# A relation layer's edge list in groups of two tiles instead of four, with four sum banks in turn

**Profiler page.** How to read it: one execution, slowest core, us unless ns; L and a number is a source line. 1 busy time by engine, 2 the same in 40 slices (tenths; PEclk the granted TensorE clock), 3 DMA queues, 4 the chain that set the end, 5 groups by cost and what they waited for, 6 DMA issues and landing times. The chain is left out here.

```text
span 2866.0 us, 37598 instructions
## 1 busy us (share of the span) xinstructions
PE 2459.3 (86%) x13188; PEld 1901.4 (66%) x13188; DVE 1609.1 (56%) x2632; ACT 1027.0 (36%) x2039; POOL 1175.2 (41%) x1101
## 2 busy tenths in 40 slices
PE   2575666528899799799999999999999999989999
PEld 2464555403354478677888888888888777778887
DVE  7997999876722188434100144444445777767421
ACT  0332555434544464421211234433443544432310
POOL 0686777420173177000577633333333666600000
PEclk8687888757899989899999999999999999999999
DMA  3003555443344413342222265555554666655124
GB/s 103 1 29 88 149 147 147 88 112 124 107 129 126 124 38 82 122 161 93 93 96 78 81 184 173 162 183 171 170 174 146 193 180 217 194 203 205 34 88 131
DMA packets 203728, 367.26 MB, mean 128 GB/s; under 512 B 40347, under 2 KB 101522, under 8 KB 203414
## 3 DMA queue, kind: packets, MB, share of 16 engines
q1 hardware_dynamic: 147392, 223.46, 23.5%
q0 software_dynamic: 55072, 138.94, 18.3%
q10 hardware_dynamic: 1078, 2.47, 0.4%
HBM read 267.06 MB, written 96.18 MB: 127 GB/s over the span
## 5 line engine op out<-in xcount | busy, mean ns | idle before, releaser
L1915 PE MATMUL bank<-r_w_hi,r_hT_hi 128*128 128x512 f32 x1600 | 633.1, 396 | 7.2 <-PE bank L1917 5.5
L1917 PE MATMUL bank<-r_w_hi,r_hT_lo 128*128 128x512 f32 x1600 | 625.2, 391 | 0.0
L1916 PE MATMUL bank<-r_w_lo,r_hT_hi 128*128 128x512 f32 x1600 | 624.5, 390 | 0.0
L1659 POOL DMA_INDIRECT r_got<-t_y,r_meta x392 | 386.6, 986 | 474.9 <-PE bank L1886 352.2
L1788 DVE SCALAR_TENSOR_TENSOR r_got<-r_got,r_weigh,r_g_hi 128x512 fp32r<-128x512 f32 x392 | 274.8, 748 | 241.1 <-ACT r_g_hi L1694 240.4
L1915 PEld LDWEIGHTS bank<-r_w_hi,r_hT_hi 128*128 128x128 f32 x1600 | 301.5, 188 | 78.1 <-issue 12.6
L1917 PEld LDWEIGHTS bank<-r_w_hi,r_hT_lo 128*128 128x128 f32 x1600 | 301.4, 188 | 64.4
L1916 PEld LDWEIGHTS bank<-r_w_lo,r_hT_hi 128*128 128x128 f32 x1600 | 301.9, 189 | 60.0
L1297 POOL DMA_INDIRECT t_list<-rec,cell x160 | 216.4, 1352 | 299.5 <-issue 201.2
L1744 DVE TENSOR_TENSOR r_w_lo<-r_stage,r_w_hi 128x512 fp32r<-128x512 f32 x160 | 108.3, 692 | 390.7 <-ACT r_w_hi L1677 390.0
L1694 ACT ACTIVATE r_g_hi<-r_got,r_weigh 128x512 fp32r<-128x512 f32 x392 | 264.7, 718 | 146.2 <-DMA r_got<-t_y,r_meta 123.1
(11 more groups left out here) (397 smaller groups left out, 4373.1 us busy)
## 6 DMA issues: line engine op xcount, KB each, us to landing
t_y<-r_y SPq DMA_DIRECT2D x160, 256.0 KB
r_stage<-in_L_gnn_weight_dram SPq DMA_DIRECT2D x128, 256.0 KB
t_tiles<-u_pairs SPq DMA_DIRECT2D x52, 320.0 KB, 2.7
a_c_in<-t_tiles SPq DMA_DIRECT2D x128, 130.0 KB
m_xrq<-t_xr SPq DMA_DIRECT2D x208, 64.0 KB
t_x<-x SPq DMA_DIRECT2D x20, 512.0 KB, 5.0
t_counts<-a_c_out SPq DMA_DIRECT2D x64, 100.0 KB
q_p<-t_counts SPq DMA_DIRECT2D x10, 640.0 KB
```

Source lines behind the costliest of these rows:

```text
L1659: pool.indirect_dma_start(out=got[:, slot, :].bitcast(F32), out_offset=None, in_=t[f"y{f}"][:, :], in_offset=bass.IndirectOffsetOnAxis(ap= ...
L1915: nc.tensor.matmul(ps[s % 4][:, :], hT_hi[:, k, rows], w_hi[:, k, :], start=(k == 0), stop=False)
L1916: nc.tensor.matmul(ps[s % 4][:, :], hT_hi[:, k, rows], w_lo[:, k, :], start=False, stop=False)
L1917: last = nc.tensor.matmul(ps[s % 4][:, :], hT_lo[:, k, rows], w_hi[:, k, :], start=False, stop=(k == KD - 1))
```

**Old kernel.**

| what | value |
|---|---|
| time, median of 3 | 2855.3 us (2854.44 to 2858.38) |
| the profiled execution's own time | 2867.83 us |
| its span | 2866.0 us |
| TensorE matmuls busy | 2459.3 us (86%) |
| VectorE busy | 1609.1 us (56%) |
| ScalarE busy | 1027.0 us (36%) |
| GpSimd busy | 1175.2 us (41%) |
| the relation phase's products, first to last | 1182.8 to 2507.2 us |

**Task.**

```python
msgs = x[src]
out = x @ root + bias
for r in range(weight.shape[0]):          # 8 relations
    mask = (edge_type == r).astype(x.dtype)
    sums = segment_sum(msgs * mask[:, None], dst, num_segments=n)
    cnt = segment_sum(mask, dst, num_segments=n)
    mean = sums / maximum(cnt, 1.0)[:, None]
    out = out + mean @ weight[r]
u = out
z = concatenate([u, x], axis=1) @ w_gate + b_gate
h = tanh(u) * z + x * (1.0 - z)
```

**Change tried.** The group becomes two tiles (QT = 2), so that the list has 88 groups and 176 tiles. Four banks (4 to 7) and four pairs of places for gathered rows are used in turn, where there were two banks and two quads of places: eight places as before. A slot has three spots for sums instead of two (after k = 2, after k = 5 and at its end), and five groups are counted in a slot instead of three, with four buffers. Each group still has one one-hot instruction and one add into x. A small helper table of the list's construction becomes 16 bits wide.

```diff
@@ -38,7 +38,7 @@
 AL = 320
 PUTS_A1 = 72
 BF16 = mybir.dt.bfloat16
-QT = 4
+QT = 2
 QE = QT * P
 NQ = (E + NT * (QE - 1)) // QE
 LT = NQ * QT
...
@@ -289,7 +289,7 @@
         dst_f, blk = sb("dst_f", [P, EC]), sb("blk", [P, EC])
         rquads, rquads16, rbq = sb("rquads", [P, 1]), sb("rquads16", [P, 1], F16), sb("rbq", [P, NQ])
         rfirst, rbase = sb("rfirst", [P, NT]), sb("rbase", [P, NT])
-        over = sb("over", [P, NQ, NT])
+        over = sb("over", [P, NQ, NT], F16)
         cell_i = sb("cell_i", [P, 2, EC], I32)
 
         s_x = [sem(f"x_in{i}") for i in range(NT)]
...
@@ -1549,7 +1549,8 @@
         WN = 2 * R + 4
         RS = 2 * R * NT
         SLOTS = WN * NT
-        WS, YB, GB, CB, HB = 4, 3, 2 * QT, 2, 6
+        WS, YB, CB, HB, PR, XS, CP = 4, 3, 4, 6, 4, 3, 5
+        GB = PR * QT
         weight, root, gate = a["L2_gnn_weight"], a["L2_gnn_root"], a["L2_gnn_w_gate"]
 
         def matrix(w):
...
@@ -1560,9 +1561,9 @@
 
         C0, W0 = NT, 3 * NT
         FIRST = [R * NT + 3, 2 * R * NT + 3]
-        spots = [[2 * s + x for s in range(FIRST[f], (R * NT * (f + 2) if f == 0 else SLOTS)) if 1 <= s % NT < NT - 1 for x in range(2)] for f in range(2)]
-
-        def quads_at(spot):
+        spots = [[XS * s + x for s in range(FIRST[f], (R * NT * (f + 2) if f == 0 else SLOTS)) if 1 <= s % NT < NT - 1 for x in range(XS)] for f in range(2)]
+
+        def pairs_at(spot):
 
             return [f * NQ + i for f in range(2) for i in range(NQ) if spots[f][i * len(spots[f]) // NQ] == spot]
...
@@ -1572,7 +1573,7 @@
         y = sb("y", [P, YB, HALF])
         got = sb("got", [P, GB, HALF], F32R)
         g_hi = sb("g_hi", [P, HB, HALF], F32R)
-        one_hot = sb("one_hot", [P, 2, QE], F32R)
+        one_hot = sb("one_hot", [P, PR, QE], F32R)
         early = sb("early", [P, CB * QE], F16)
         oh, bias = early[:, :].rearrange("p (u e) -> p u e", e=QE), early[:, :].bitcast(F32)
         oht = sb("oht", [P, CB, QT * R], F16)
...
@@ -1653,9 +1654,9 @@
                 for i in range(NQ):
                     n = f * NQ + i
                     for j in range(QT):
-                        slot = (n % 2) * QT + j
-                        if n >= 2:
-                            pool.wait_ge(s_agg, (n - 2) * QT + j + 1)
+                        slot = (n % PR) * QT + j
+                        if n >= PR:
+                            pool.wait_ge(s_agg, (n - PR) * QT + j + 1)
                         pool.indirect_dma_start(out=got[:, slot, :].bitcast(F32), out_offset=None, in_=t[f"y{f}"][:, :],
                                                 in_offset=bass.IndirectOffsetOnAxis(ap=meta[:, i * QT + j, 0:1], axis=0)).then_inc(s_got[slot], 16)
...
@@ -1684,8 +1685,8 @@
 
             def part(n):
                 for j in range(QT):
-                    slot, e = (n % 2) * QT + j, (n % NQ) * QT + j
-                    act.wait_ge(s_got[slot], 16 * (n // 2 + 1))
+                    slot, e = (n % PR) * QT + j, (n % NQ) * QT + j
+                    act.wait_ge(s_got[slot], 16 * (n // PR + 1))
                     before = n * QT + j - HB
                     if before >= 0:
                         act.wait_ge(s_agg, before + 1)
...
@@ -1776,14 +1777,14 @@
 
             def agg_one_hot(n):
                 i = n % NQ
-                if n >= 2:
-                    dve.wait_ge(s_agg, (n - 1) * QT)
-                nc.vector.tensor_tensor(one_hot[:, n % 2, :].rearrange("p (t d) -> p t d", d=P), along[:, :].unsqueeze(1).to_broadcast([P, QT, P]),
+                if n >= PR:
+                    dve.wait_ge(s_agg, (n - PR + 1) * QT)
+                nc.vector.tensor_tensor(one_hot[:, n % PR, :].rearrange("p (t d) -> p t d", d=P), along[:, :].unsqueeze(1).to_broadcast([P, QT, P]),
                                         dl[:, i * QT:(i + 1) * QT].unsqueeze(2).to_broadcast([P, QT, P]), ALU.is_equal).then_inc(s_onehot, 1)
 
             def part(n):
                 for j in range(QT):
-                    slot, e = (n % 2) * QT + j, (n % NQ) * QT + j
+                    slot, e = (n % PR) * QT + j, (n % NQ) * QT + j
                     dve.wait_ge(s_ghi, n * QT + j + 1)
                     nc.vector.scalar_tensor_tensor(out=got[:, slot, :], in0=got[:, slot, :].bitcast(F32), scalar=weigh[:, e:e + 1],
                                                    in1=g_hi[:, (n * QT + j) % HB, :].bitcast(F32), op0=ALU.mult, op1=ALU.subtract).then_inc(s_glo, 1)
...
@@ -1795,7 +1796,7 @@
                 if updates[0]:
                     dve.wait_ge(s_u, updates[0])
                 row = X[:, bass.ds(blk, 1), f * HALF:(f + 1) * HALF].rearrange("p b c -> p (b c)")
-                update(nc.vector.tensor_tensor(row, row, ps[4 + n % 2][:, :], ALU.add))
+                update(nc.vector.tensor_tensor(row, row, ps[4 + n % PR][:, :], ALU.add))
 
             def read(s):
...
@@ -1832,7 +1833,7 @@
                     low(b + 2)
                 if s - 1 >= RS:
                     read(s - 1)
-                for i in range(3 * (s - C0), 3 * (s - C0) + 3):
+                for i in range(CP * (s - C0), CP * (s - C0) + CP):
                     if 0 <= i - CB < NQ:
                         count_add(i - CB)
                     if 0 <= i < NQ:
...
@@ -1877,20 +1878,20 @@
 
             def sums(n):
                 pe.wait_ge(s_onehot, n + 1)
-                if n >= 2:
-                    pe.wait_ge(s_u, u_done[n - 2])
+                if n >= PR:
+                    pe.wait_ge(s_u, u_done[n - PR])
                 for j in range(QT):
                     pe.wait_ge(s_glo, n * QT + j + 1)
-                    lhs = one_hot[:, n % 2, j * P:(j + 1) * P]
-                    nc.tensor.matmul(ps[4 + n % 2][:, :], lhs, g_hi[:, (n * QT + j) % HB, :], start=(j == 0), stop=False)
-                    nc.tensor.matmul(ps[4 + n % 2][:, :], lhs, got[:, (n % 2) * QT + j, :], start=False, stop=(j == QT - 1)).then_inc(s_agg, 1)
+                    lhs = one_hot[:, n % PR, j * P:(j + 1) * P]
+                    nc.tensor.matmul(ps[4 + n % PR][:, :], lhs, g_hi[:, (n * QT + j) % HB, :], start=(j == 0), stop=False)
+                    nc.tensor.matmul(ps[4 + n % PR][:, :], lhs, got[:, (n % PR) * QT + j, :], start=False, stop=(j == QT - 1)).then_inc(s_agg, 1)
 
             u_done, total, due = {}, 0, -1
             for s in range(SLOTS):
                 if RS <= s - 1 < RS + 2 * NT:
                     total += 1
-                for x in (1, 2):
-                    for n in quads_at(2 * s + x):
+                for x in range(1, XS + 1):
+                    for n in pairs_at(XS * s + x):
                         if due >= 0:
                             total += 1
                             u_done[due] = total
...
@@ -1917,19 +1918,19 @@
                     last = nc.tensor.matmul(ps[s % 4][:, :], hT_lo[:, k, rows], w_hi[:, k, :], start=False, stop=(k == KD - 1))
                     if b == NT - 1:
                         last.then_inc(s_wfree, 1)
-                    if k == 3:
-                        for n in quads_at(2 * s):
+                    if k in (2, 5):
+                        for n in pairs_at(XS * s + k // 3):
                             sums(n)
-                    if k in (1, 4) and 0 <= 3 * (s - C0) + k // 4 < NQ:
-                        count(3 * (s - C0) + k // 4)
+                    if k % 2 == 1 and 0 <= CP * (s - C0) + k // 2 < NQ:
+                        count(CP * (s - C0) + k // 2)
                 if b == NT - 1:
                     pe.wait_ge(s_wfree, (w + 1) * KD)
                     nc.tensor.sem_inc(s_prod, 1)
                 else:
                     last.then_inc(s_prod, 1)
-                if 0 <= 3 * (s - C0) + 2 < NQ:
-                    count(3 * (s - C0) + 2)
-                for n in quads_at(2 * s + 1):
+                if 0 <= CP * (s - C0) + CP - 1 < NQ:
+                    count(CP * (s - C0) + CP - 1)
+                for n in pairs_at(XS * s + XS - 1):
                     sums(n)
```

**After the run.** The kernel now needs 1.2% less time.

With the change the kernel takes 2824.1 us (median of 4, 2822.73 to 2828.63) against 2856.84 us before (median of 4, 2854.44 to 2869.38): ratio 0.9878, 95% interval 0.9861 to 0.9895: 35 us less by the ratio, 32.7 us by the two medians. The forecast was 2842 us, with 2833 as its lower end. The direction was right; the gain was more than twice the forecast.

What follows compares the result with a forecast made beforehand. The prediction took TensorE to set the pace where the change acts, with VectorE becoming a co-limit in the second half. It summed 2855.3 - 18.2 (matmuls) - 2 (counting) + 7 (VectorE) = 2842 us, range 2833 to 2854.

Steps and rivals of the forecast that it cites:

- put the gathers at nothing: Relation phase: gathers, conversions and weight fetches of the removed tiles run beside TensorE, so dropping them gives nothing directly.
- charged 7 us for VectorE: Second half: 0.3 us in each of 30 slots holding sums, 9 us, less what empty slots win back, rounded to 7.
- 80 matmuls of 0.228 us leave TensorE, 18.2 us: Sums, both halves: 40 tiles of two matmuls removed, 18.2 us of TensorE, all on the path.
- the 2 us set down for the counting: Counting: its matmuls fall from 196 to 176, about 2 us more saved.
- the waits of the second half come from a nearly full VectorE: Second half: VectorE is busy 62 to 63 of 80 us, and TensorE already waits there for parts of gathered rows.
- 8.4 us had been forecast: Second-half slot: three pairs of about 2.5 us and a 0.84 us read on VectorE, against 8.2 us of TensorE.
- 30 us may be lost because every pair waits in turn: Rival: each of 30 slots loses 1 us waiting for gather, ScalarE, VectorE, add; 2865 us; chance of slower 0.07.

**Why the prediction was right in direction and too small in size.**

The main cause: in the second half of the sums, between the last products, the kernel before was paced by GpSimd, which needed 1.32 us for each gathered tile where the sums could take one every 1.29 us, and could run only eight tiles ahead. The change lists 176 tiles instead of 196. This half became 25.1 us shorter (322.2 to 297.1 us), and only 9.2 us of it are matmuls; 15.9 us are waits that hung on the gathers. With 44 of the 49 groups of four summed, so 176 tiles without the finer grain, 19.7 us of the 25.1 were reached (302.5 us); the other 5.4 us came with the groups of two. The first half gave another 10.6 us. In sum 35.7 us, and 35 us were timed (ratio 0.9878; 32.7 us by the medians). The forecast of 13 us less had put the gathers at nothing and charged 7 us for VectorE that did not come: these two terms, 22.9 us together, are about the whole miss.

- **That 80 matmuls of 0.228 us leave TensorE, 18.2 us: right in the second half, not separated in the first.** With every other gather of the second half left out, so that the others come in time, it took 302.9 us with 196 tiles and 293.7 us with 176, a difference of 9.2 us for 40 matmuls, or 0.23 us each. The first half has no waits for parts and fell by 10.6 us, near the 9.1 us of its matmuls plus the 2 us set down for the counting. But the kernel with 44 groups of four summed, which counts as before, fell there by only 6.2 us; the other 4.4 us are the counting, the grain and the spread of 1 to 2 us between executions, and stay unresolved.

- **That gathers run beside TensorE and give nothing directly: this step failed, and with it the size.** It is true of the first half. In the second, four or eight tiles are asked for in a slot, 6.5 on average and one every 1.29 us (one every 1.14 us in a slot of eight, 40 matmuls of 0.228 us), and GpSimd starts one every 1.25 us at best and every 1.32 us on average (200.2 us busy and 195 gaps of 0.30 us for 196 gathers). Twenty gathers at that price are 26 us of GpSimd, and the half became 25.1 us shorter; that these agree is partly chance, as twenty fewer in groups of four made it only 19.7 us shorter. When the kernel before gathered only every other tile there and did all other work, it took 2843.25 us against 2862.99 us, and the waits of the sums for their rows went from 28.6 us to 0.2. The rows still landed 3.6 us after their gather was issued, where it had been 3.8. The profile before held the sign: GpSimd was only 41% busy over the span, but in the second half its rows stood one behind the other with the same gap of 0.30 us, and VectorE waited for ScalarE, which waited for the gathers. GpSimd also stood idle for 50 us more than its gaps while all eight places were full. Whether more places would have taken the waits away as fewer tiles did was not tried.

- **That the waits of the second half come from a nearly full VectorE, and that pairs add 7 us: wrong in cause and sign.** VectorE did get busier (67.2 of 80 us against 61.9, which the prediction read as 62 to 63), but a pair with its add took about 2.34 us, not 2.5: an add that no read follows lets the next instruction start after 0.60 us, where 0.79 had been taken from one that a read followed. A slot with three pairs and a read is 3.30 + 2 x 2.34 = 8.0 us, just below TensorE's 8.2 us, where 8.4 us had been forecast. With half the gathers, the kernel of 88 pairs needed 293.7 us for the stretch, which is the 302.9 us of 196 tiles in quads less 40 matmuls of 0.228 us (293.8 us): VectorE's extra 39 adds cost nothing there. Even 98 pairs cost at most 2.9 us (305.8 us with half the gathers).

- **That 30 us may be lost because every pair waits in turn: it did not happen.** The waits for the parts of gathered rows fell to 1 us.

The pair cycle of VectorE after the change, in the timeline (start, duration):

```profile
2289.34 0.69 DVE L1799 TENSOR_TENSOR x<-x,bank 128x512 f32 x1
2290.14 0.69 DVE L1808 TENSOR_TENSOR x<-x,bank 128x512 f32<-128x512 f32 x1
2290.97 0.42 DVE L1782 TENSOR_TENSOR r_one_hot<-along,r_dl 128x256 fp32r<-128x256 f32 x1
2291.31 1.41 DVE L1789 SCALAR_TENSOR_TENSOR r_got<-r_got,r_weigh,r_g_hi 128x512 fp32r<-128x512 f32 x2
2292.64 0.68 DVE L1799 TENSOR_TENSOR x<-x,bank 128x512 f32 x1
2293.24 0.42 DVE L1782 TENSOR_TENSOR r_one_hot<-along,r_dl 128x256 fp32r<-128x256 f32 x1
2293.57 1.41 DVE L1789 SCALAR_TENSOR_TENSOR r_got<-r_got,r_weigh,r_g_hi 128x512 fp32r<-128x512 f32 x2
2295.24 0.69 DVE L1799 TENSOR_TENSOR x<-x,bank 128x512 f32 x1 [0.26 <-PE bank L1887]
```

From add to add it is 3.30 us with a read between, and 2.60 us without, of which 0.26 us is a wait.

How much is the grain? In quads (groups of four tiles), the kernel with only 44 of 49 quads summed took 27 us less than before (ratio 0.9906). In pairs with the list padded back to 196 tiles, it took the same as before (ratio 1.0009). So smaller groups matter above all because they need less padding. At 176 tiles the pairs gave 5.4 us more in the second half (302.5 to 297.1 us), at 196 tiles 1.4 us. The Trainium skill, Perfetto Trace Analysis, section Optimizing Scalar/DVE Operations, says that splitting instructions can let work finish sooner where those engines are not full but cause gaps elsewhere. Here VectorE's one-hot instruction was split (from 128x512 to 128x256) and its parts were not, and no run shows what that split alone is worth; the waits began at the gathers. Which part of the grain gives the 5.4 us, the even spots (three pairs in nearly every slot, where it was one quad or two), the pairs or the four banks, was not tried and stays open.

**What to carry to other kernels.**

An engine that is 41% busy over the span can be the one that sets the pace in a stretch of 300 us. Read its own timeline in the stretch that counts: here instructions one behind the other with a constant gap of 0.30 us meant that it was full, whatever the busy share said, and its long idle times lay where its buffers were full. When a change removes units of work, price a unit at each engine of the stretch. The price at the engine that paces it, here 1.32 us for a tile at GpSimd and not 0.46 us at TensorE, was the most that a unit brought here: it holds only until the next engine sets the pace, and 20 tiles fewer brought 19.7 us in quads and 25.1 us in pairs, not 26.

Before a new cost is charged to an engine, follow the wait there to its end. That TensorE waited for VectorE was the last link of a chain that began at a gather.

**What the runs showed of the hardware.**

A gather of 128 rows of 2 KB keeps GpSimd for 0.94 to 0.95 us in half of the cases (median 0.949, longest 1.49), and the next starts 0.30 us after its end at the earliest. In the second half before, the 44 gathers in whose first 0.94 us no part of VectorE ran took 0.95 us in the mean and 0.98 at most. The 109 that shared 0.3 us or more of it with a part took 1.07 us in the mean, and some much more: 1.47 us for the one at 2303.87, under four parts in a row. With 98 pairs instead of 49 quads, and so more of VectorE's instructions, the 196 gathers of the second half kept GpSimd for 212.1 us instead of 200.2. The Trainium skill, GPSIMD Engine Reference, section 1 Specifications, states that GpSimd's interface to SBUF is shared with VectorE and contended by VectorE instructions with two SBUF inputs. The parts read two tensors from SBUF, so the trace agrees, with 1.47 against 0.95 us; no run here isolated it. If that is the reason, more work for an engine with room slows the one that has none: at 98 pairs a gather cost 1.38 us ((212.1 + 58.5) / 196) instead of 1.32 us.
